# Expert steps of a graph layer: additions of one expert without a wait between them, and the second table of steps made later

### Which function is being tuned?

```python
def _L0_ffn_ref(x, Wg, bg, W1, b1, W2, b2):      # x: (1, 6250, 256), E=8, H=512, K=2
    gate_scores = x @ Wg + bg
    _, idx = jax.lax.top_k(gate_scores, K)
    mask = jax.nn.one_hot(idx, E, dtype=x.dtype).sum(axis=-2)
    ...
    h = jax.nn.gelu(jnp.einsum('td,edh->teh', xf, W1) + b1[None], approximate=False)
    y = jnp.einsum('teh,ehd->ted', h, W2) + b2[None]
    out = jnp.einsum('ted,te->td', y, mf)
    return out.reshape(Bv, Sv, Dv)
...
x = x + _L0_ffn_ref(_layernorm(x, axis=-1)[None], ...)[0]
```

### What does the change do?

Within the early steps from step 8 on, and within the late steps that are neither mixed nor right behind a mixed one, GpSimd reads an entry of a new table `k.runs`: 0 if the step has the same expert as the step before, 32 if it has another one or is padding. It then waits on the landings of the three steps before with this number in place of 32: with 0 that asks only for the uses of these buffers one round of the ring earlier. All other steps wait for the three steps before to have landed. VectorE makes `k.runs` behind the second table with three more operations, GpSimd waits for it (`table_ready` 3) before its first addition, and VectorE takes the results of steps 0 and 1 before it makes the second table.

```diff
--- before.py
+++ after.py
@@ -1624,8 +1624,14 @@
                 def store(s, q):
                     pool.wait_ge(y_ready, s + 1)
 
-                    if not isinstance(s, int) or s >= 1:
-                        pool.wait_ge(stored[(q - 1) % RING], (s - 1 - (q - 1) % RING) * (32 // RING) + 32)
+                    if not isinstance(s, int) or EARLY > s >= 2 * RING or s >= EARLY and not mixed(s) and not mixed(s - 1):
+                        new = nc.values_load_multi_w_load_instructions(k.runs[:, bass.ds(place_of(s), 1)], engines=[mybir.EngineType.Pool],
+                                                                       min_val=0, max_val=32)[1][0]
+                        for d in range(1, RING):
+                            pool.wait_ge(stored[(q - d) % RING], (s - d - (q - d) % RING) * (32 // RING) + new)
+                    else:
+                        for d in range(1, min(s, RING - 1) + 1):
+                            pool.wait_ge(stored[(q - d) % RING], (s - d - (q - d) % RING) * (32 // RING) + 32)
                     pool.sem_inc(k.taken, 1)
                     for u in range(2):
                         if u and mixed(s):
@@ -1634,7 +1640,8 @@
                         nc.gpsimd.indirect_dma_start(k.out, bass.IndirectOffsetOnAxis(ap=idx[:, q, u:u + 1], axis=0),
                                                      y[:, q, u], None, compute_op=ALU.add).then_inc(stored[q], 16)
 
-                tiles(pool, EARLY, EARLY % RING, RING, store)
+                pool.wait_ge(k.table_ready, 3)
+                tiles(pool, EARLY, 2 * RING + EARLY % RING, RING, store)
                 for s in range(EARLY, PAST_MIXED):
                     store(s, s % RING)
                 tiles(pool, SLOT_STEPS, (SLOT_STEPS - PAST_MIXED) % RING, RING, store, PAST_MIXED)
@@ -1757,7 +1764,7 @@
                 for s in (n, n + 1):
                     gelu(s, s)
 
-            def biases(dve):
+            def biases(dve, first):
                 def bias_down(s, q):
                     if mixed(s):
                         halves = [(slice(u, u + 1), e) for u, e in enumerate(experts_of_halves(mybir.EngineType.DVE, s))]
@@ -1772,8 +1779,13 @@
                                                        be2[:, bass.ds(e, 1), :].to_broadcast([P, at.stop - at.start, D]), ALU.add)
                     last.then_inc(y_ready, 1)
 
-                dve.wait_ge(k.bias_in, 16 * (E + 1))
-                tiles(dve, EARLY, EARLY % RING, RING, bias_down)
+                if first:
+                    dve.wait_ge(k.bias_in, 16 * (E + 1))
+                    dve.wait_ge(k.table_ready, 1)
+                    for s in range(2):
+                        bias_down(s, s)
+                    return
+                tiles(dve, EARLY, (EARLY - 2) % RING, RING, bias_down, 2)
                 for s in range(EARLY, PAST_MIXED):
                     bias_down(s, s % RING)
                 tiles(dve, SLOT_STEPS, (SLOT_STEPS - PAST_MIXED) % RING, RING, bias_down, PAST_MIXED)
@@ -1846,6 +1858,7 @@
         jump = sb("r_jump", [1, E])
         steps_of = sb("r_steps_of", [1, BATCHES])
         past = spare((max(EARLY, LATE, BATCHES), E))[0:1]
+        runs_f = sb("r_runs_f", [1, SLOT_STEPS])
         slot_f = sb("r_slot_f", [1, 2, max(EARLY, LATE)])
         odd = sb("r_odd", [1, E])
         odd_end = sb("r_odd_end", [1, E])
@@ -2277,9 +2290,15 @@
                         inverse(g + 2)
                     if g == LAST - 1:
                         fill()
+                biases_of(dve, True)
                 close()
                 dve.wait_ge(k.table_ready, 2)
-                biases_of(dve)
+                link(nc.vector.tensor_tensor(runs_f[:, 1:SLOT_STEPS], k.slots[:, 1, 1:SLOT_STEPS], k.slots[:, 1, 0:SLOT_STEPS - 1],
+                                             ALU.not_equal))
+                link(nc.vector.scalar_tensor_tensor(runs_f[:, 1:SLOT_STEPS], k.slots[:, 0, 1:SLOT_STEPS], float(E * REGION),
+                                                    runs_f[:, 1:SLOT_STEPS], ALU.is_ge, ALU.max))
+                nc.vector.tensor_scalar(k.runs[:, 1:SLOT_STEPS], runs_f[:, 1:SLOT_STEPS], 32.0, None, ALU.mult).then_inc(k.table_ready, 1)
+                biases_of(dve, False)
 
             @block.gpsimd
             def _(pool):
@@ -2333,6 +2352,7 @@
         k.norm1 = keep("norm1", [P, 2, DH])
         k.norm2 = keep("norm2", [P, 2, DH])
         k.slots = keep("slots", [1, 2, SLOT_STEPS], I32)
+        k.runs = keep("runs", [1, SLOT_STEPS], I32)
         k.halves = keep("halves", [1, 2, 2 * MIXED], I32)
         k.acc = keep("acc", [P, NT, XW])
         k.own = keep("own", [P, NTP, H])
```

### What did one profiled run look like?

The page is one execution under the profiler, slowest core; times in us unless marked ns, Lnnn a source line. Parts: engine busy times, 40 slices in busy tenths (PEclk is TensorE's granted clock), DMA queues, the critical chain, the costliest instruction groups (busy, mean ns, idle before and its releaser), DMA issues. The chain is left out here.

```text
span 2126.0 us, 43126 instructions
## 1 busy us (share of the span) xinstructions
PE 1874.6 (88%) x9692; PEld 1598.5 (75%) x9693; DVE 1509.5 (71%) x3660; ACT 1191.8 (56%) x2806; POOL 1212.7 (57%) x1207
## 2 busy tenths in 40 slices
PE   2995899999999999999999999788968699999993
PEld 1774687877787787877778887587857688888883
DVE  6985799999999999999999999984467611111000
ACT  3562676767676766767667676565456332233220
POOL 3336777777777777777777777100016754443334
PEclk9998999999999999999999999999955599999997
DMA  7767788878788777878888787176014667666553
GB/s 211 256 249 243 237 240 240 237 238 238 237 237 243 236 237 237 239 239 237 237 240 237 235 241 232 56 213 221 0 50 161 210 163 163 148 147 164 128 128 45
DMA packets 256725, 422.50 MB, mean 199 GB/s; under 512 B 45801, under 2 KB 128088, under 8 KB 256652
## 3 DMA queue, kind: packets, MB, share of 16 engines
q1 hardware_dynamic: 154608, 223.36, 32.9%
q0 software_dynamic: 65408, 153.31, 29.3%
q10 hardware_dynamic: 36636, 45.00, 6.7%
HBM read 358.65 MB, written 62.86 MB: 198 GB/s over the span
## 5 line engine op out<-in xcount | busy, mean ns | idle before, releaser
L848 POOL DMA_INDIRECT ring<-xl_rows,a_idx x928 | 888.9, 958 | 289.9 <-issue 251.4
L1165 PE MATMUL a_f_ps<-a_xr_w,a_hot_n 128*128 128x256 f32 x1856 | 527.7, 366 | 91.9 <-DMA ring<-xl_rows,a_idx 63.1
L1167 PE MATMUL a_f_ps<-ring,ident 128*128 128x256 f32 x1856 | 555.6, 381 | 0.0
L1165 PEld LDWEIGHTS a_f_ps<-a_xr_w,a_hot_n 128*128 128x128 f32 x1856 | 335.1, 190 | 214.4 <-issue 119.5
L1180 PE MATMUL a_o_ps<-ring,a_hot_e 128*128 128x264 f32 x1856 | 487.4, 387 | 2.2 <-DVE acc L1060 1.5
L1180 PEld LDWEIGHTS a_o_ps<-ring,a_hot_e 128*128 128x128 f32 x1856 | 347.1, 190 | 57.3 <-issue 3.7
L1023 DVE SCALAR_TENSOR_TENSOR a_pos<-a_f_ps,att_cols 128x512 f32<-128x512 f32 x464 | 315.9, 681 | 31.9 <-PE a_f_ps L1167 30.4
L1033 DVE TENSOR_REDUCE a_lg<-a_pos 128x8 f32<-128x512 f32 x464 | 316.4, 682 | 24.7 <-PE a_sm_ps L1190 24.0
L1047 DVE TENSOR_TENSOR ring<-ring,a_sm_ps (+1 forms) x464 | 315.6, 680 | 0.0
L1634 POOL DMA_INDIRECT out_dram<-ring,x_idx x106 | 165.9, 1565 | 239.4 <-issue 173.7
L922 ACT ACTIVATE a_far_e<-iota_row,a_near_rel 128x128 f32<-128x128 f32 x928 | 294.8, 388 | 1.3
(11 more groups left out here) (382 smaller groups left out, 2577.3 us busy)
## 6 DMA issues: line engine op xcount, KB each, us to landing
a_xr_w<-xr_rows SPq DMA_DIRECT2D x464, 256.0 KB, 4.0
a_rel_bc<-rel_rows ACTq DMA_DIRECT2D x116, 256.0 KB
ring<-in_L_ffn_W_dram SPq DMA_DIRECT2D x57, 512.0 KB, 4.6
ring<-xl_rows,a_idx POOLq DMA_INDIRECT x928
xr_rows<-ring SPq DMA_DIRECT2D x50, 256.0 KB, 2.1
ring<-disp_rows SPq DMA_DIRECT2D x49, 257.0 KB, 2.8
xl_rows<-halls SPq DMA_DIRECT2D x50, 132.0 KB, 1.8
j_xl<-xl_rows SPq DMA_DIRECT2D x25, 264.0 KB, 3.4
```

The costliest lines, as they stand in the source:

```text
L848: nc.gpsimd.indirect_dma_start(xl_e[:, p * T + 2 * h + u, :], None, k.xl_rows, bass.IndirectOffsetOnAxis(ap=idx[:, p, 2 * h + u:2 * h + u ...
L1165: nc.tensor.matmul(f_ps[:, slot(h), u, :], hot_n[:, j % 2, 2 * g + u, :], xr_w[:, h % XR, a, :].bitcast(F32R), start=(a == 0), stop=False)
L1167: last = nc.tensor.matmul(in_heads(f_ps[:, slot(h), u, :]), k.ident[:, :], heads_of(xl_e[:, p * T + 2 * h + u, :])[:, :, 0:C], start=False ...
```

### How long did it take before?

| | before |
|---|---|
| time, median of 3 runs | 2129.74 us (2127.81 to 2133.27) |
| the profiled execution's own time | 2127.88 us |
| its span | 2126.0 us |
| TensorE busy over the span | 1874.6 us (88%) |
| VectorE busy | 1509.5 us (71%) |
| GpSimd busy | 1212.7 us (57%) |
| first and last addition issued (GpSimd) | 1718.1 us, 2121.5 us |
| landing of an addition after its issue, least, median, most | 3.5, 4.6, 7.1 us |

### What did the forecast say?

The prediction saw a full TensorE beside a chain of serial additions that falls behind and ends the kernel. Saving 22 us behind TensorE's last product and 8.8 us of TensorE time, 30.8 us in all, gave 2099 us, range 2091 to 2110.

### What happened to the run time?

The kernel now needs 1.5% less time.

The changed kernel takes 2095.98 us (median of 8 runs, 2093.49 to 2097.1), against 2127.9 us (2122.74 to 2133.27) for the kernel before, timed beside it. The ratio is 0.9847, with a 95% interval of 0.9833 to 0.9861: 31.9 us less. The prediction was 2099 us, in a range of 2091 to 2110.

What follows compares the result with a forecast made beforehand.

Steps and rivals of the forecast that it cites:

- the queue that stands at the end: Behind TensorE's last product: additions of one expert no longer wait, so roughly 12 us remain instead of 34, 22 us less.
- One or two additions: After TensorE's last product: what remains besides VectorE's 0.9 us, as the last steps are probably padding and so serial.
- its idle time and the lowered clock, 8.8 us: TensorE near the end: regains idle time of 3.7 and 3.6 us and about 1.5 us of lowered clock, 8.8 us.
- The idle time: TensorE near the end: regains 3.7 us of 50 in one stretch and 3.6 us in the last.
- the clock: TensorE near the end: regains about 1.5 us lost to lowered clock.
- The sum, 30.8 us: Whole kernel: 22 us less behind TensorE's last product plus 8.8 us regained by TensorE.
- The two terms: End of the kernel: 22 us less behind TensorE's last product, and 8.8 us of TensorE time regained.
- TensorE's term: TensorE near the end: 8.8 us regained from idle time and lowered clock.
- Under load the additions need nearly 8 us a step: Expert steps before the change: serial additions exceed TensorE's step and fall behind, up to the ring's four steps.
- The first addition starts 3 to 4 us later: Start of additions: the moved second table delays them through the first eight steps; TensorE's buffers should absorb it.
- The way to be slower: Additions: register load and denser traffic slow each by over a microsecond, most steps still waiting; about 2145 us, slower 0.02.

### Why was the prediction right?

The main cause of the outcome is the wait that was removed between the additions of one expert: with that alone, and the tables made where they were before, the kernel took 0.9848 of the time before, and with the whole change 0.9847 (31.9 us less). The second part of the change, making the second table only after the first two results, brings nothing. With every addition still waiting, and GpSimd waiting for the table, it costs 1.0% (about 20 us).

- *The additions are a chain of their own behind a full TensorE, and relaxing their waits removes the queue that stands at the end.* Right in mechanism and in size. Behind TensorE's last product 33.9 us were forecast to become about 12, and 11.3 were measured, 22.6 us less. "One or two additions" were assumed to stand in a row there, and it was one: the last step's additions waited for those of the step before (2.85 us), while those of the step before started 2.4 us behind VectorE, like steps that don't wait.
- *TensorE gets back its idle time and the lowered clock, 8.8 us.* Right in kind and too small. From VectorE's first taking of results to its last it is 378.1 us instead of 397.0, but part of that is VectorE waiting for ring buffers behind TensorE's last products (in the kernel before it took the last results at 2099.6 us, 7.5 us after TensorE's end). From the start of the first down product to TensorE's end it is 381.7 us instead of 393.1, so 11.4 us. The idle time was right: 7.3 us were forecast, and 7.2 us of idle time stood in that span before and none after. The mis-sized term is the clock, with 1.5 us. That is what the one dip behind 2019 us cost (5.30 - 3.62 = 1.7 us in one down product). A second dip stood in the last stretch, where the forecast priced only idle time: from 2060 to 2070 us the granted clock was 0.83 in the mean of its two levels (1.2 and 2.4 GHz), and four transposes and the down product behind them took 5.7 us instead of 4.2, another 1.5 us. About 1 us of the 11.4 stays unexplained.
- *The sum, 30.8 us.* The two profiled spans differ by 30.7 us, and the medians by 31.9. That the spans agree with the forecast to 0.1 us is luck. The two terms add up to 22.6 + 11.4 = 34.0 us, of which 3.3 are lost again ahead of the first down product, which started at 1698.96 us before and at 1702.28 us in the profiled execution after. The unchanged stages differ by such amounts between executions: VectorE took step 0 at anything from 1702.6 to 1710.5 us in the ten profiles. So a shortfall of 2.6 us in TensorE's term and one of 0.6 us behind it met a loss of 3.3 us that nobody forecast.
- *Under load the additions need nearly 8 us a step, more than TensorE's 7.35, and so fall behind.* Wrong for the early half. There they keep pace, 7.26 us a step, with a lag of 15 to 18 us (how far a step's additions start behind VectorE's taking of its results) that they had from the start. They fall behind from the first mixed step, 27, on, whose two halves have an expert each and are added one after the other: the two steps from 26 to 28 took them 19.5 us and TensorE 14.8, and the three ordinary ones behind took 24.4 us against 22.1. At step 34 the ring's four buffers are used up. A relaxed wait thus earned little or nothing where the lag was within the ring: with both tables made first and the waits relaxed in the late steps only, the ratio is already 0.9857 (0.9842 to 0.9872).
- *The first addition starts 3 to 4 us later, and this is absorbed.* In the whole change it is: 4.9 us later, seven waits of VectorE (47.2 us), and not one stall of TensorE. But it is absorbed only because the relaxed waits make it up from step 8 on. With the early steps' waits kept, the same delay made VectorE wait for additions from step 8 on; it was 18.5 us late by step 27, and the ratio was 0.992 instead of 0.9857. A start made 5.3 us later in the kernel before, with nothing else changed, cost 0.53% (0.35 to 0.72%), about 11 us; the moved table with its wait, and all additions waiting, cost 0.98% (0.76 to 1.2%).
- *The way to be slower: a costly register load and denser additions.* Neither shows. Two DMAs of GpSimd stand 0.30 us apart with the load between them, and where additions overlap, GpSimd spends 3.74 us a step.

What the additions may overlap is set by the data: the steps of one expert write different rows. The Trainium skill, on the page "DMA: Bandwidth & Descriptors", section "Rules for kernel authors", says that an accumulating DMA reads its destination and writes it later, so that another write of the same bytes in between is lost. No run here shows that, as all kernels kept the waits between experts and on padding rows; it is the reason why a wait was kept there. What it still costs is a gap in the chain of additions, 3.48 us of idle GpSimd before step 9 in the kernel after.

Left open: what in the shared DMA traffic lengthens the additions once the ring is used up. From 1740 to 1900 us the median landing was 5.3 us instead of 4.7, with the loads issued at the same moment; the same page, in "Issuing engines are not separate DMA queues", says that DMAs from all issuing engines run on the same 16 DMA engines and interleave. The trace fits that only in part. The weight loads land later too (4.7 instead of 4.2 us), but they needed 4.5 us also where the additions were not late, the loads of rows took no longer (2.7 against 2.8 us), and no run here moved the loads by themselves.

### What carries over to other kernels?

For a side chain behind a full engine, plot the lag per step before pricing its waits: a lag within the ring is free wherever it stands in the middle, it costs once in full if it stands at the end, and beyond the ring it becomes time of the main engine, of which later slack gave back little here (2.4 of 18.5 us). Price the stages together and not one by one: with the table moved, relaxing the early steps gained 1.1% and relaxing the late ones 0.8%, both together only 1.5%, and with the tables made first the late steps gave 1.4% of it alone. And when a wait is added to the start of such a chain for the sake of a table, look at how near the ring is to its limit.

### What did the runs show that was not expected?

- A delay of 5.3 us at the start of the chain of additions was 5.0 us at step 9, 9.3 at step 12, 19.9 at step 26 and 14.7 at the end. The chain ran at 7.47 us a step while the ring had room (steps 2 to 9), at 8.6 us from step 9 to 12, where VectorE began to wait, and at 7.99 us behind that (steps 12 to 26, no mixed step among them). It shrank again as the kernel before fell behind too, from its first mixed step on.
- The additions landed in a median of 5.3 us with the ring used up for most of the stretch and 4.7 us with room in it, over the same 160 us, though the DMA engines then moved 144 instead of 156 GB/s.
- An entry of a table in SBUF, loaded to a register by GpSimd between additions, left the gap between two indirect DMAs at 0.30 us.
